# Two attentions of a small transformer: bf16 pieces and trips through DRAM, or fp32 in 32-row tiles and one pipeline over the batches

**Profiler page.** One profiled execution on the slowest core, in us unless ns is written; L12 is line 12 of the kernel. 1 busy time (PEld: TensorE's weight loads), 2 busy tenths in 40 slices (PEclk: granted clock), 3 DMA queues, 4 the chain that ended last, 5 costly groups with the idle time before them and its releaser, 6 DMA issues. The chain is left out here.

```text
span 5169.0 us, 158967 instructions
## 1 busy us (share of the span) xinstructions
PE 4117.2 (80%) x61691; PEld 2312.6 (45%) x61691; DVE 3179.9 (62%) x4806; ACT 2669.4 (52%) x5232; POOL 2506.7 (48%) x3733
## 2 busy tenths in 40 slices
PE   4566689898898898999654465789889889889897
PEld 1222155555555555555311111455555555555554
DVE  3334476676676676667444354667667667666675
ACT  1122266666666666666321122466666666666665
POOL 1000076666666666666300000666666666666663
PEclk6666699999999999999865666899999999999999
DMA  3110111111111111111111101111111111111111
GB/s 71 19 17 9 13 31 31 47 32 43 35 31 43 35 47 31 43 37 32 31 22 21 23 11 17 26 31 45 33 39 39 31 43 35 39 39 31 31 35 26
DMA packets 131772, 167.18 MB, mean 32 GB/s; under 512 B 39938, under 2 KB 77694, under 8 KB 129630
## 3 DMA queue, kind: packets, MB, share of 16 engines
q1 hardware_dynamic: 131166, 157.59, 12.8%
HBM read 48.06 MB, written 8.78 MB: 11 GB/s over the span
## 5 line engine op out<-in xcount | busy, mean ns | idle before, releaser
L614 DVE TENSOR_TENSOR ROTB<-R,TAB 128x1024 f32<-128x1024 f32 x768 | 933.1, 1218 | 513.1 <-ACT ROTB L1098 502.9
L1246 POOL TENSOR_TENSOR QN<-ROTB 128x512 f32<-128x512 f32 x768 | 978.6, 1274 | 233.0 <-DVE ROTB L614 218.2
L1098 ACT ACTIVATE ROTB<-R 128x512 f32<-128x512 f32 x768 | 445.2, 593 | 987.6 <-PE R L839 985.7
L839 PE MATMUL R<-W,XS 128*128 (+1 forms) x1536 | 873.4, 652 | 91.9 <-DVE ROTB L614 71.8
L1278 POOL TENSOR_TENSOR QN<-QN,SY 128x512 f32<-128x512 f32 x768 | 785.4, 1044 | 30.2 <-POOL SY L1271 0.3
L1209 POOL TENSOR_TENSOR NY<-NV,NHALF 128x4 f32<-128x4 f32 x68 | 70.0, 1029 | 1356.4 <-DVE NV L349 1356.4
L1049 ACT ACTIVATE VT<-R 128x1024 f32<-128x1024 f32 x256 | 247.4, 1022 | 717.4 <-PE R L761 717.1
L875 PEld LDWEIGHTS S<-CON,QN 128*128 128x128 f32 x3072 | 381.1, 144 | 360.4 <-issue 342.8
L605 DVE TENSOR_REDUCE SS<-ROTB 128x8 f32<-128x512 f32 x768 | 508.0, 677 | 43.3 <-ACT ROTB L1098 43.2
L576 DVE TENSOR_REDUCE MXS<-S 128x8 f32<-128x512 f32 x384 | 247.1, 685 | 417.9 <-PE S L825 416.8
L738 PE MATMUL M<-OT,KT 96*128 96x512 bf16 x512 | 240.3, 521 | 317.4 <-DVE OT L485 130.2
(11 more groups left out here) (154 smaller groups left out, 6735.0 us busy)
## 6 DMA issues: line engine op xcount, KB each, us to landing
VT<-VT SPq DMA_DIRECT2D x960, 64.0 KB
VT<-VT SPq DMA_DIRECT2D x192, 192.0 KB
W<-in_L_ffn_Wqkv_dram SPq DMA_DIRECT2D x12, 1536.0 KB, 7.3
WO<-in_L_ffn_Wo_dram SPq DMA_DIRECT2D x12, 512.0 KB, 5.3
scr_parts<-GG SPq DMA_DIRECT2D x8, 768.0 KB, 3.7
VT<-scr_parts SPq DMA_DIRECT2D x48, 128.0 KB
W<-in_L_ffn_W_dram SPq DMA_DIRECT2D x12, 341.0 KB, 3.3
KT<-scr_parts SPq DMA_DIRECT2D x24, 128.0 KB
```

Source lines behind the costliest of these rows:

```text
L614: vec.tensor_tensor(out=T12[:, j % 2, :, :].rearrange("p w (h f) -> p w h f", f=LD), in0=QBK[j % 2].rearrange("p (h f) -> p h f", f=LD).un ...
L839: ten.matmul(QBK[j % 2], XS[:, 128 * m:128 * m + 128], W[:, (s // B) % 2, T * j:T * j + T], start=True, stop=True).then_inc(qk_mm, 1)
L1098: sca.activation(SQ[:, j % 2, :], QBK[j % 2], ACT.Square).then_inc(sq_done, 1)
L1246: gp.tensor_tensor(out=QN[:, j, :].rearrange("p (h z f) -> p h z f", z=2, f=LD // 2), in0=T12[:, j % 2, 0, :].rearrange("p (h z f) -> p h ...
```

**Starting point.**

- median of three runs: 5160.7 us
- profiled execution: 5170.82 us, span 5169.0 us
- busy, of the span: PE 80%, VectorE 62%, ScalarE 52%, GpSimd 48%
- first attention and loading, 0 to 655 us: granted clock 0.65 to 0.73
- first stack, 655 to 2540 us: PE busy 1676.0 of 1885 us, clock 0.93
- second attention, 2540 to 3240 us: PE busy 358.3 of 700 us, clock 0.65
- second stack, 3240 to 5169 us: PE busy 1704.5 of 1929 us, clock 0.92

**Computes.**

```python
x = x + attn_a(layernorm(x))      # touched
x = x + stack(layernorm(x))
x = x + attn_b(layernorm(x))      # touched
x = x + stack(layernorm(x))
# attn_a: xn = layernorm(x) * ln_g + ln_b; q, k, v = xn @ W + b, split by feature into 16 heads of 8
#   y = softmax(q k^T / sqrt(8)) v, over all 512 keys of the batch
# attn_b: Q = (x @ Wq.T).reshape(16, b, s, 8), K and V alike: a "head" is a stretch of rows, not of features,
#   so 4 batches x 512 tokens x 128 features are re-cut in memory order; for one batch, head h takes
#   the tokens 32h to 32h+31 and cuts each one's 128 features into 16 rows of 8
#   out = softmax(Q K^T) V, y = out + x, then normalized over (tokens, features) of each batch
```

**Change tried.** The pieces, the DRAM scratch and the second-attention result's trip are gone. The weight matrices of q and k are copied into a padded layout, 8 columns of each head at the start of every 32, so that the projection itself leaves each head on its own 32 partitions, in fp32: four heads of a group in one 128-partition tile. One row below the 8 features carries the maximum for the queries and -1 for the keys. Both kinds of scores are fp32 matmuls with 32 rows of the array; the products with the values stay as they were. For the second attention the re-cut is made by the projection's output position (64 small matmuls for q and as many for k) and by GpSimd copies. All engines walk one list of blocks: a block is four heads by 128 keys, 16 blocks a batch, 64 an attention. TensorE's peaks run five blocks ahead, and the normalization and projection of the next batch (PRE) and the end of the last one (POST) are placed at fixed blocks of the running batch. Three PSUM banks form a ring for everything that VectorE reads; R4 is used in two pairs of banks that ScalarE reads. The attentions are unrolled instead of looped. Each weight matrix of the first stack is loaded after the vectors as before, the second layer's now last. The stack's own instructions are not changed.

```diff
-Q_PARTS = (0, 0, 1, 1, 0, 2)
-K_PARTS = (0, 1, 0, 1, 2, 0)
-MROW = 96
...
+LEAD = 5
+BLOCKS = 16
+PRE = ({"mean0": 0, "var0": 1, "spread0": 2, "mean1": 3, "var1": 4, "spread1": 5, "q": 7, "k": 8, "v": 9},
+       {"sum": 2, "mean0": 3, "var0": 4, "spread0": 5, "q": 7, "k": 8, "v": 9})
+POST = ({"outs": 1, "att": 2, "mean": 3, "var": 4, "spread": 5},
+        {"outs": 1, "att": 3, "stat0": 5, "square": 6, "stat1": 7, "x": 8, "mean": 9, "var": 10, "spread": 11})
+LAST = 13
...
+        QS = KT[:, :, :].rearrange("p h t -> p (h t)")[:, 0:8 * T].rearrange("p (r g t) -> p r g t", r=2, g=4)
+        KS = OT[:, :, :].rearrange("p (r g) t -> p r g t", r=2)
+        Q2 = ROTB[:, 4 * T:6 * T].rearrange("p (r t) -> p r t", r=2)
...
+        RING = [MB[0], MB[1], SB[1]]
...
+        def ahead_of(p, i):
+            b, k = i // BLOCKS + 1, i % BLOCKS
+            return (b, k) if 0 <= b < B else (None, k)
+        def behind(p, i):
+            b, k = i // BLOCKS - 1, i % BLOCKS
+            return (b, k) if 0 <= b < B else (None, k)
+        def heads_at(i):
+            b, k = divmod(i - 1, BLOCKS)
+            if k % 4 or not 4 <= i - 1 <= BLOCKS * B:
+                return None
+            return divmod((i - 1) // 4 - 1, 4)
+        def block_of(p, u):
+            return (B * p + u // BLOCKS, u // 4 % 4, u % 4) if 0 <= u < BLOCKS * B else None
+        def norms(p, b, z):
+            return (2 * b + z if p == 0 else 2 * B + b) + 1
+            def part(p):
...
+                def fill(*key):
+                    f = len(ring_no)
+                    ring_no[key] = f
+                    pe.wait_ge(ring_read, seen(f - 2))
+                    return RING[f % 3]
+                def fill_pair(*key):
+                    f = len(pair_no)
+                    pair_no[key] = f
+                    pe.wait_ge(pair_read, seen(f - 1))
+                    return 2 * (f % 2)
...
+                def peaks(L, j):
+                    c, g, m = block_of(p, L)
+                    if L % 4 == 0 and j == 2:
+                        pe.wait_ge(pair_read, pair_no["k", c, 1] + 1)
+                    bank = fill("peak", c, g, m, j)
+                    r = slice(32 * j, 32 * j + 32)
+                    ten.matmul(bank[:, :], QS[r, c % 2, g, 128 * m:128 * m + 128], KS[r, c % 2, g, :],
+                               start=True, stop=True).then_inc(ring_full, 1)
+                def turn_peaks(c, g):
+                    pe.wait_ge(ring_read, ring_no["peak", c, g, 3, 1] + 1)
+                    bank = fill("turn", c, g)
+                    for m in range(4):
+                        last = ten.transpose(bank[:, 128 * m:128 * m + 128], MXP[:, g % 2, m, :], IDF)
+                    last.then_inc(ring_full, 1)
+                def keys(u, z):
+                    c, g, m = block_of(p, u)
+                    if m == 0 and z == 0:
+                        pe.wait_ge(ring_read, ring_no["turn", c, g] + 1)
+                    assert fill_pair("keys", c, g, m, z) == 2 * z
+                    for j in (2 * z, 2 * z + 1):
+                        r = slice(32 * j, 32 * j + 32)
+                        last = ten.matmul(R4[:, j, :], KS[r, c % 2, g, 128 * m:128 * m + 128], Q2[r, g % 2, :],
+                                          start=True, stop=True)
+                    last.then_inc(pair_full, 1)
+                def weigh(u):
+                    c, g, m = block_of(p, u)
+                    pe.wait_ge(pair_read, pair_no["keys", c, g, m, 1] + 1)
+                    if m == 0:
+                        pe.wait_ge(os_ready, 4 * c + g)
+                    if g == 0 and m == 0:
+                        pe.wait_ge(va_ready, c + 1 if p == 0 else B + 16 * (c - B + 1))
+                    for j in range(4):
+                        last = ten.matmul(OB[32 * j:32 * j + 32, :], VAS[c % 2][:, 4 * g + j, m, :],
+                                          PX[:, m % 2, j, :], start=(m == 0), stop=(m == 3))
+                    last.then_inc(pv_mm, 1)
+                def project(name, z, b):
+                    c = B * p + b
+                    xn = XNS[b % 2]
+                    for h in range(2):
+                        j0 = fill_pair(name, c, h)
+                        if p == 0:
+                            for g in (j0, j0 + 1):
+                                last = ten.matmul(R4[:, g, :], WP[:, z, 4 * g:4 * g + 4, :], xn[:, :],
+                                                  start=True, stop=True)
+                        else:
+                            by_chunk = xn[:, :].rearrange("p (g j t) -> p g j t", g=4, j=4)
+                            for h8 in range(8):
+                                for j in range(4):
+                                    last = ten.matmul(
+                                        R4[32 * j:32 * j + 32, j0 + h8 // 4, 128 * (h8 % 4):128 * (h8 % 4) + 128],
+                                        WP[:, z, 8 * h + h8, :], by_chunk[:, :, j, :], start=True, stop=True)
+                        last.then_inc(pair_full, 1)
...
+                for i in range(-BLOCKS, BLOCKS * B + LAST):
+                    here, lead = block_of(p, i), block_of(p, i + LEAD)
+                    if here:
+                        keys(i, 0)
+                    if lead:
+                        peaks(i + LEAD, 2)
+                        peaks(i + LEAD, 3)
+                    if here:
+                        keys(i, 1)
+                    if lead:
+                        peaks(i + LEAD, 0)
+                        peaks(i + LEAD, 1)
+                    if (i + LEAD) % 4 == 0 and block_of(p, i + LEAD - 1):
+                        turn_peaks(*block_of(p, i + LEAD - 1)[0:2])
+                    if block_of(p, i - 1):
+                        weigh(i - 1)
+                    if heads_at(i):
+                        heads(B * p + heads_at(i)[0], heads_at(i)[1])
...
@@ VectorE
+                def peaks(L, j):
+                    c, g, m = block_of(p, L)
+                    bank = taken("peak", c, g, m, j)
+                    at = 32 * j + DH
+                    vec.tensor_reduce(out=MXP[:, g % 2, m, at:at + 1], in_=bank[:, :], op=ALU.max, axis=AX)\
+                       .then_inc(ring_read, 1)
+                def lower(c, g):
+                    bank = taken("turn", c, g)
+                    vec.tensor_tensor(out=Q2[:, g % 2, :], in0=bank[:, :], in1=QS[:, c % 2, g, :], op=ALU.add)\
+                       .then_inc(ring_read, 1)
+                def heads(c, g):
+                    bank = taken("heads", c, g)
+                    by_query = bank[:, :].rearrange("p (m j e) -> p m j e", m=4, j=4)
+                    rd = RD[:, g % 2, :].rearrange("p (m j) -> p m j", m=4)
+                    vec.reciprocal(rd, by_query[:, :, :, DH]).then_inc(rd_ready, 1)
+                    dve.wait_ge(rd_ready, 4 * c + g + 1)
                     if p == 0:
+                        dst = AQ[:, :, 32 * g:32 * g + 32]
                     else:
+                        dst = AN[:, g, :].rearrange("p (m f) -> p m f", m=4)
+                    vec.tensor_tensor(out=dst.rearrange("p m (j d) -> p m j d", j=4), in0=by_query[:, :, :, 0:DH],
+                                      in1=rd.unsqueeze(3).broadcast_to([128, 4, 4, DH]), op=ALU.mult)\
+                       .then_inc(ring_read, 1)
...
@@ ScalarE
+                    if block_of(p, i):
+                        c, g, m = block_of(p, i)
                         for z in range(2):
+                            act.wait_ge(pair_full, pair_no["keys", c, g, m, z] + 1)
+                            act.wait_ge(pv_mm, seen(BLOCKS * c + 4 * g + m - 1))
+                            sca.activation(PX[:, m % 2, 2 * z:2 * z + 2, :], R4[:, 2 * z:2 * z + 2, :], ACT.Exp)\
+                               .then_inc(pair_read, 1)
+                    if i % 4 == 0 and block_of(p, i - 1):
+                        c, g, m = block_of(p, i - 1)
+                        act.wait_ge(pv_mm, BLOCKS * c + 4 * g + 4)
+                        if g >= 2:
+                            act.wait_ge(ring_full, ring_no["heads", c, g - 2] + 1)
+                        elif c > B * p:
+                            act.wait_ge(ring_full, ring_no["heads", c - 1, g + 2] + 1)
+                        sca.activation(OS[:, g % 2, :], OB[:, :], ACT.Copy).then_inc(os_ready, 1)
...
@@ SyncE
-            load_layer(1, 1)
             load_wo(0)
             load_w1(0)
             load_w2(0)
-            def part(p):
...
+            sp.wait_ge(wqkv_loaded, 16)
+            load_layer(1, 1)
```

More of the change, by code:

```diff
@@ L55 @@
 SHIFTS = len(V_COPIES)
-VEC_LOADS = 5 + 2 * FT + 3 + 2
+VEC_LOADS = 3 + 8 + 2 * FT + 3 + 2
 LOG_LIFT = 20
 LOG_EXP = "natural_log_exp_and_others"
-LINKS = [31, 50]
 def host_constants():
@@ L315, in steps @@
                 body(i)
[L317 to L339, removed]
         def ln_center(k):
@@ new lines, in spread @@
+                def spread(key, root):
+                    bank = fill("spread", *key)
```

(208 more changed lines are left out.)

734 lines of the change are left out of this document (278 added, 456 removed).

**Estimate beforehand.** The busiest engine of a block was to set the attentions' pace, VectorE and TensorE nearly level; 325 + 345 = 670 us in place of 1330, a gain of 660 us, gave 4500 us, range 4390 to 4640.

**Outcome.** Run time went down by 9.4%.

The changed kernel takes 4675.9 us (median of four executions, 4664.3 to 4685.3) against 5162.9 us for four of the kernel before, a ratio of 0.9056 (95% interval 0.9042 to 0.9070), or 487 us less. The profiled execution has a span of 4670.1 us against 5169.0. That is faster, as forecast, but 176 us more than the 4500 us predicted and above the range, which ended at 4640.

What follows compares the result with a forecast made beforehand.

Steps and rivals of the forecast that it cites:

- much of the attentions was waiting: Both attentions, 1330 us: no engine full; of a batch of about 160 us TensorE is busy 97 and VectorE 67.
- fp32 products of 32 rows overlap: Attention scores on TensorE: if 32-row tiles go four at a time, eight scores are two rounds of about 1 us.
- The rival: Attentions: 32-row tiles one after another, about 5550 us at 0.65 clock, 5050 at full; chance of slower by over 0.2% 0.03.
- A block at 3.9 us: Attentions: each block takes 3.2 us, 3.9 with in-order waits; sixty-four blocks are 250 us.
- two rounds of scores: TensorE in an attention block: eight score products in two rounds of about 1 us; the values take 1.2 us.
- in-order waits between VectorE and TensorE: Attention block: the two engines nearly level at 3.2 us; waits between them raise it to 3.9 us.
- Filling, draining and projections: Attentions: added by estimate to the 250 us of blocks, some 75 us in the first and 95 us in the second.
- The stacks stay as they are: The stacks outside the attentions: no change in time, so nothing added to or taken from the forecast.

**Why the prediction was right in its direction and wrong in its size.**

**The main cause.** The change made the kernel 487 us faster because TensorE no longer waits in the attentions. Their time fell from 622 and 702 us to 389 and 385, and TensorE's idle time in them from 602 us to 50. Its busy time stayed at 367 and 356 us, because two things cancel. The new layout gives TensorE more to do, and without the waits it ran at a higher granted clock: 444 us of its work in the two attentions were done at the lower level of 1.2 GHz before, 85 after. If work at 1.2 GHz counts half, an estimate from the trace's own clock records, TensorE had 501 us of work at 2.4 GHz before and 681 after. So the clock paid for some 180 us of added work.

With the overlap of the batches alone undone, the attentions took 499 and 518 us (one execution): 242 of the 550 us come from the overlap, and 308 from the rest, which is the new layout without trips through DRAM or splitting, and the new order within a batch. How these 308 divide was not tried. VectorE's direct waits for the trips show in the kernel before, for its second attention:

```profile
DVE KT L485 <- DMA VT<-scr_parts: 98.4, 4, 32.3
...
DVE XC L533 <- DMA PT<-scr_att: 37.6, 4, 9.8
```

That is 136 us in four batches, none of which is left. So the argument that much of the attentions was waiting was right, and so was the expectation that fp32 products of 32 rows overlap. In the timeline after, the round behind four such products began 0.96 us after them (222.27 and 223.23 us); a full fp32 product of the stack takes 0.88 us, so a round gains about 4 x 0.88 / 0.96 = 3.7 times. The rival, such products one after another at 5050 to 5550 us, did not come.

The Trainium skill, page "TensorE: Matmul & The Clock Gate", section "Why this matters for your kernels", gives 3.07 times for four products of 32 rows and 512 columns. By the 3.7 above, these fp32 rounds come nearer to four.

**A block at 3.9 us: right number, wrong steps.** A block is four heads by 128 keys. Its work on TensorE is three kinds of products: the peaks (scores by query, whose maxima VectorE takes), the scores by key, and the products with the values. From the first score by key on, they fill about 251 us of TensorE in each attention, every moment counted once and given to the record that began first, or 3.92 us a block; 250 was forecast. But the forecast had two rounds of scores, the values, and 0.7 us for in-order waits between VectorE and TensorE. In fact there are three steps of scores, because four peaks share three PSUM banks, and the fourth waits until VectorE has read the first and then runs alone. So the 0.7 us was taken up by one wait and the product behind it, which the forecast did not name; that the sum came out right is luck.

In the kernel after, a block that carries nothing else takes 4.01 us. With VectorE's reads cut to half it fell to 3.74 us, and with the fourth product cut to a quarter to 3.37. A ring of four banks was not tried. The last blocks of an attention, which have no peaks beside them, take 2.2 to 3.7 us.

The Trainium skill, page "TensorEngine Tiling (Array Packing)", section "PSUM Bottleneck", warns that the copy out of PSUM may become the bottleneck once tiling has sped TensorE up. The two runs show it here as the latency of one read, not as VectorE's total work, which fills 208 of the first attention's 389 us.

**Filling, draining and projections: 75 and 95 us forecast, 138 and 134 measured.** This is the first term that was mis-sized. The attentions' 388.8 and 385.1 us less the 251 of the products leave 138 and 134 us. They are: 51 and 43 us until the first score by key, some 18 of each the first peaks; 14 and 28 us after the last products with the values; and some 72 and 63 us of projections, normalization and transposes in line with the blocks. Once TensorE is full (99% busy between 100 and 400 us), these no longer hide: a block that carries a projection takes 7.5 to 8.5 us instead of 4.01.

**"The stacks stay as they are": wrong by 51.5 us for the first.** This is the second term, put at nothing because the stack's instructions are the same. They are, but the unrolled attention ahead of them moved their place in TensorE's program. In the stack's bursts of tiny matmuls TensorE has waits with no releaser at fixed places of each loop turn. They grew from 36.0 to 67.6 us in the scores and from 11.9 to 26.0 us in the values, while the wait at the head of a turn shrank from 86.0 to 74.4. All of TensorE's idle time in the stack rose from 213.5 to 244.1 us. With 54 tiny matmuls put ahead of the first attention, which moves the program and makes that attention 6 us longer, the idle time was 211.0 us and the stack took 1903.8 again, while the second stack took 53 us more. In the three other runs (VectorE's reads halved, the fourth product cut to a quarter, batches one after another), where these waits stood at the same places as in the kernel after, the idle time was 242 to 244 us and the stack took 1941 to 1946. So 31 us of the 51.5 are waits that hang on the place.

The other 21 us are longer busy time (1690.1 to 1711.0), and nearly all of that is the clock: 193 us of TensorE's work in the stack were done at 1.2 GHz before and 229 after. Counted half, they leave 1593 and 1596 us of work. What moved the clock stays open; in the three other runs, with the waits at the same places, the work at 1.2 GHz was 201 to 212 us. The second stack kept its time by chance: its idle time rose from 216.5 to 240.5 us, and its work at 1.2 GHz fell from 211 to 156.

The Trainium skill, page "Runtime: NRT & Kernel Launch", section "Instruction fetch mechanics", says that the stream comes in blocks of 256 instructions and that crossing one is mostly hidden. The distances agree: counted in all instructions of TensorE's queue, the stalls of the first stack after are 512, 767, 513 and 255 apart, and 216 instructions put in front (108 records, each a matmul and its weight load) moved them by 40, which is 256 less 216. The cost is not hidden here. That the fetching makes the stalls is argued from these distances alone.

**The sum.** 4509 us by the profiled spans (5169 less 660), plus 64 and 40 us in the attentions (388.8 for 325, 385.1 for 345), plus 51.5 us in the first stack, plus 6 because the attentions before were 1324 us and not 1330, gives 4670, the span measured. So the two terms that failed explain the miss: 104 us in the attentions, nearly all of it filling, draining and projections, and 51.5 in the first stack.

**What to carry to other kernels.**

When overlap makes an engine full, price everything that it does, small transposes and normalizations too, because what used to sit in gaps is now added to the end. Count the buffers between a producer and its reader for each round: four results in three banks cost one product's full time, even though the reader was not full. Read equal busy times together with the clock, since more work at a higher clock can look like the same work. Where a stage of tiny instructions in a loop follows unrolled code, compare its own idle time and clock before and after, since its place in the program can move it: 31 us of waits in 1904 here.

**What the runs showed of the hardware.**

- Moving the program by 216 instructions took the first stack from 1955.1 to 1903.8 us and the second from 1915.1 to 1967.9 (2.6 and 2.8%). TensorE's idle time fell by 33 us in the one and rose by 16 in the other; the rest is busy time. In the kernel after, the largest stall inside the first stack's bursts stood at record 614 of the loop turn, 20 times in the trace, 1.66 us on average, between matmuls that follow each other every 14 ns (352 us of busy time for 24576 records).
- With work at 1.2 GHz counted half, TensorE's work in a stack came to 1592 to 1602 us in all twelve stacks traced, while its busy time ranged from 1671 to 1712 us. So the differences in busy time are nearly all the clock.
- Four 32-row fp32 products to four banks start within 0.02 us of each other (from 222.27 us), and the next round follows at 0.96 us.
- The granted clock followed TensorE's gaps: 0.66 and 0.65 in the attentions before, 0.93 and 0.92 after, 0.83 and 0.78 with the same number of records but seams between the batches. After such a seam, in which TensorE had idled between short normalization steps, the peaks of the next batch ran for 15 us without a gap, mostly at the lower level of 1.2 GHz (stretch of the run without overlap, columns as above):

```profile
184.60:200.00 15.40, 15.40 (x34) 7.63 (x34) 11.38 (x18) 0.00 (x0) 0.00 (x0) 0.57 0.00 0
```

The plain block of the kernel after shown above ran at 2.4 GHz, and VectorE was busy for 3.27 of its 4.01 us:

```profile
222.27:226.28 4.01, 4.01 (x26) 1.27 (x25) 3.27 (x5) 1.94 (x2) 0.00 (x0) 1.00 0.00 0
```
